# GpSimd multiplies the values by their inverse norms, between its first pattern product and the gathers

**Trace summary.** The page is one execution under the profiler, slowest core; times in us unless marked ns, Lnnn a source line. Parts: engine busy times, 40 slices in busy tenths (PEclk is TensorE's granted clock), DMA queues, the critical chain, the costliest instruction groups (busy, mean ns, idle before and its releaser), DMA issues.

```text
span 1528.3 us, 19285 instructions
## 1 busy us (share of the span) xinstructions
PE 1109.9 (73%) x5921; PEld 849.3 (56%) x5921; DVE 1269.2 (83%) x1546; ACT 792.0 (52%) x1610; POOL 765.0 (50%) x596
## 2 busy tenths in 40 slices
PE   4355696869788796866969696883977878586834
PEld 2324474747566574745747474672755657374623
DVE  4653899898997997879978979797789898799976
ACT  3424475664647474554646556373545657365321
POOL 2073424365645355375455444657614544554673
PEclk9987897989999898878979798897989989798866
DMA  7333242332415152331524233152331516242111
GB/s 213 97 100 93 54 135 59 117 105 67 145 48 170 39 156 70 107 118 53 152 66 130 76 108 103 51 166 64 111 87 56 146 38 180 56 123 79 40 41 35
DMA packets 111558, 147.37 MB, mean 96 GB/s; under 512 B 15777, under 2 KB 85089, under 8 KB 110945
## 3 DMA queue, kind: packets, MB, share of 16 engines
q1 hardware_dynamic: 102240, 125.15, 27.3%
q0 software_dynamic: 8192, 16.79, 3.4%
q10 hardware_dynamic: 1024, 4.20, 2.1%
HBM read 113.95 MB, written 32.14 MB: 96 GB/s over the span
## 4 chain that ended last, share of the span: by engine, by line
PE 48%; issue 13%; DVE 12%; POOL 12%; ACT 11%; DMA 1%; SPq 1%; ACTq 0%; DVEq 0%; POOLq 0%
PE ps_r L786 8%; PE ps_t L739 7%; PE ps_h L660 7%; PE ps_q L739 5%; PE ps_f L668 5%; PE ps_t L746 4%; POOL sqx L1259 3%; PE ps_k L726 3%; POOL rows_in L1294 3%; POOL prod L1268 3%; POOL got L1309 2%; DVE pat L1689 2%; ACT hid L1122 2%; POOL prod L1276 2%; DVE xy L1481 1%
## 5 line engine op out<-in xcount | busy, mean ns | idle before, releaser
L786 PE MATMUL ps_r<-sqx,mats 128*128 128x512 f32 x256 | 182.9, 853 | 199.5 <-POOL sqx L1259 181.1
L1276 POOL TENSOR_TENSOR prod<-expo,vT 128x512 f32<-128x512 f32 x192 | 236.9, 1266 | 137.6 <-DVE u L1689 97.7
L1268 POOL TENSOR_TENSOR prod<-kq 128x1024 f32<-128x1024 f32 x64 | 149.9, 2364 | 283.1 <-ACT kq L1057 283.0
L1122 ACT ACTIVATE hid<-ps_h,w_tile 128x128 f32<-128x128 f32 x624 | 178.5, 371 | 138.0 <-PE ps_h L660 132.1
L1689 DVE TENSOR_REDUCE pat<-prod 128x128 f32<-128x2048 f32 x96 | 217.1, 2275 | 0.6
L660 PEld LDWEIGHTS ps_h<-turned,w_tile 128*128 128x128 f32 x1248 | 172.5, 207 | 78.0 <-issue 54.2
L660 PE MATMUL ps_h<-turned,w_tile 128*128 128x128 f32 x1248 | 180.9, 292 | 37.8 <-issue 18.8
L786 PEld LDWEIGHTS ps_r<-sqx,mats 128*128 128x128 f32 x256 | 59.4, 257 | 267.3 <-POOL sqx L1259 187.2
L1259 POOL TENSOR_TENSOR sqx<-sqx,sqy 128x512 f32<-128x512 f32 x64 | 87.0, 1380 | 226.3 <-ACT sqy L1037 160.6
L1665 DVE TENSOR_TENSOR prod<-expo,ps_v 128x2048 f32<-128x2048 f32 x80 | 180.8, 2279 | 8.9 <-PE ps_t L739 5.9
L1660 DVE TENSOR_TENSOR prod<-ps_q,kq 128x1024 f32<-128x1024 f32 x128 | 150.3, 1215 | 36.4 <-PE ps_q L842 19.1
(11 more groups left out here) (265 smaller groups left out, 2075.0 us busy)
## 6 DMA issues: line engine op xcount, KB each, us to landing
w_tile<-w_cat SPq DMA_DIRECT2D x156, 514.0 KB
x_tile<-rows_in SPq DMA_DIRECT2D x156, 64.0 KB
rows_out<-turned SPq DMA_DIRECT2D x156, 64.0 KB
rows_in<-u SPq DMA_DIRECT2D x2, 2496.0 KB, 11.9
yacc<-in_L_attn_query_dram SPq DMA_DIRECT2D x16, 256.0 KB, 4.3
out_dram<-yacc SPq DMA_DIRECT2D x16, 256.0 KB, 3.2
x_sb<-in_L_attn_query_dram SPq DMA_DIRECT2D x11, 256.0 KB, 4.3
b_tile<-b_parts SPq DMA_DIRECT2D x156, 0.8 KB
```

The costliest lines, as they stand in the source:

```text
L786: nc.tensor.matmul(ps_r[:, bank, :], m, sqx[:, g, :], start=True, stop=True).then_inc(sig.sem, 1)
L1122: act.activation(hid[:, n % 2, c, :], ps_h[:, c, :], ACT.Gelu, bias=w_tile[:, n % WS, HID + HC * C + c:HID + HC * C + c + 1]).then_inc(hid ...
L1268: last = pool.tensor_tensor(set_of(2, part), q, other, ALU.mult)
L1276: last = pool.tensor_tensor(dst[:, at], w[:, at], v[:, at], ALU.mult)
```

**Timings so far.**

| What | Value |
|---|---|
| time, median of 3 runs | 1533.66 us (1532.86 to 1537.47) |
| the profiled execution's own time | 1530.29 us |
| its span | 1528.3 us |
| busy PE / DVE / ACT / POOL | 1109.9 / 1269.2 / 792.0 / 765.0 us |
| chain that ended last: PE / issue / DVE / POOL / ACT | 48% / 13% / 12% / 12% / 11% |
| mean granted TensorE clock | 0.873 of full speed |
| gather issues on POOL | 112, mean 1.15 us, most of the later ones in a step 0.94 us |
| DVE waits on PE's ps_r at line 1705 (xy) | 43.5 us in 33 waits |
| PE waits on POOL's sqx at line 786 | 181.1 us in 30 waits |

**Reference program.**

```python
def _quantum_encode(x, photonic_phases):
    norm = jnp.sqrt(jnp.sum(x * x, axis=-1, keepdims=True))
    normed = x / jnp.maximum(norm, 1e-12)
    ...
    return normed * jnp.exp(1j * phases)

qq = _quantum_encode(q, photonic_phases)
kq = _quantum_encode(k, photonic_phases)
vq = _quantum_encode(v, photonic_phases)
q_ent = _entangle(qq, entanglement_gates)
k_ent = _entangle(kq, entanglement_gates)
...
coh = jnp.exp(1j * jnp.angle(jnp.sum(vq, axis=2, keepdims=True)))
pattern = jnp.einsum('bsid,bsjd->bsij', jnp.conj(qa), ka)
...
weighted = jnp.einsum('bsij,bsjd->bsid', w.astype(jnp.complex64), vq)
```

**Patch.** The multiplication of the values by their inverse norms is taken out of DVE's `normalise` and put on GpSimd, as `normalise_values`, behind the first pattern product and ahead of the first scatters and gathers of a step. There GpSimd waits for the inverse norms. The waits that protect the buffers of vT and rnorm move with it. In step -1 it makes block 0's.

```diff
--- before.py
+++ after.py
@@ -1281,6 +1281,18 @@
                     pool.wait_ge(made.sem, made.value(k))
                     tt(sqx[:, g, :], sqx[:, g, :], sqy[:, g, :], ALU.add, summed)
 
+            def normalise_values(k):
+                pool.wait_ge(rnorm_made.sem, rnorm_made.value(k))
+                pool.wait_ge(qkv_ready.sem, qkv_ready.value(k))
+                if k >= 2:
+                    pool.wait_ge(pool_prod.sem, pool_prod.value(k - 2))
+                    pool.wait_ge(phase_ready.sem, phase_ready.value(k - 2))
+                    pool.wait_ge(v_copied.sem, v_copied.value(k - 2))
+                tt(vT[:, k % 2].rearrange("p t d j -> p t j d"),
+                   qkv[:, :, 2 * C:QKV].rearrange("p t (g d) -> p t g d", d=HD),
+                   rnorm[:].rearrange("p (t g) -> p t g", t=T)[:, :, 2 * NH:3 * NH].unsqueeze(3).to_broadcast([P, T, NH, HD]),
+                   ALU.mult, v_ready)
+
             def scatter(g, at):
                 pool.wait_ge(rows_ready.sem, rows_ready.value(g))
                 if g >= GI:
@@ -1325,6 +1337,8 @@
                 o, n = k - 1, k + 1
                 if exists(k):
                     products(k, ("pattern", 2))
+                if exists(n):
+                    normalise_values(n)
                 scatter_part(k, 0)
                 for b in gathered_at.get(k, [])[0:1]:
                     gather(b)
@@ -1536,13 +1550,12 @@
 
             def normalise(k):
                 dve.wait_ge(norm_ready.sem, norm_ready.value(k))
+                if k >= 1:
+                    dve.wait_ge(v_ready.sem, v_ready.value(k - 1))
                 dve.reciprocal(rnorm[:], norm[:]).then_inc(rnorm_made.sem, 1)
                 dve.wait_ge(rnorm_made.sem, rnorm_made.value(k))
                 if k >= 1:
                     dve.wait_ge(ct_psum.sem, ct_psum.value(k - 1))
-                if k >= 2:
-                    dve.wait_ge(pool_prod.sem, pool_prod.value(k - 2))
-                    dve.wait_ge(v_copied.sem, v_copied.value(k - 2))
                 rn = rnorm[:].rearrange("p (t g) -> p t g", t=T)
                 dve.tensor_tensor(a0[:, :, :, 0:C].rearrange("p t q (h d) -> p (t q) h d", d=HD),
                                   qkv[:, :, 0:2 * C].rearrange("p t (g d) -> p t g d", d=HD),
@@ -1550,9 +1563,6 @@
                 last_heads = qkv[:, :, 0:2 * C].rearrange("p t (q c) -> p t q c", q=2)[:, :, :, NT * HD:C]
                 last_norms = rn[:, :, 0:2 * NH].rearrange("p t (q h) -> p t q h", q=2)[:, :, :, NT]
                 tt(a0[:, :, :, C:HC1], last_heads, last_norms.unsqueeze(3).to_broadcast([P, T, 2, HD]), ALU.mult, a0_ready)
-                tt(vT[:, k % 2].rearrange("p t d j -> p t j d"),
-                   qkv[:, :, 2 * C:QKV].rearrange("p t (g d) -> p t g d", d=HD),
-                   rn[:, :, 2 * NH:3 * NH].unsqueeze(3).to_broadcast([P, T, NH, HD]), ALU.mult, v_ready)
 
             def value_phase(k):
 
```

**Predicted.** DVE was taken to bound most of a step, POOL near the middle. Routed steps +5 to +8 us, others +0 to +8, less a few us saved where DVE alone bounds, gave about +6: 1539.5 us, range 1529 to 1555.

**Effect.** New time over old: 1.0072, so slower.

| What | Before | After |
|---|---|---|
| time, median of 9 runs each | 1533.04 us (1528.55 to 1537.47) | 1544.4 us (1541.59 to 1549.96) |
| ratio to before | 1 | 1.0072, 95% interval 1.0056 to 1.0088 |
| span of the profiled execution | 1528.3 us | 1540.2 us |
| busy DVE / POOL | 1269.2 / 765.0 us | 1272.7 / 769.5 us |
| chain that ended last: PE / POOL / issue / DVE / ACT | 48% / 12% / 13% / 12% / 11% | 44% / 17% / 16% / 10% / 10% |

The account below looks back on a forecast made before the run.

Parts of the forecast that it names:

- The routed steps: In the two routed steps that also gather, 2.6 us, up to 4, are lost twice: 5 to 8 us.
- Near nothing on DVE: At DVE's a0 products beside POOL's multiplication: 1.1 us of blocking against 0.92 us saved, near zero in sum.
- The ordinary gather steps: Gathers start 5.2 us late, 2.5 us come back; the 2.7 us left meet idle times, so about nothing is lost.
- about 1 us: If POOL is the one held back, its delay passes the slack by this much in some eight gather steps.
- the slack of 2.01 + 1.63 us: Idle times further down the gather step, expected to absorb 2.7 us of delay.
- The sum, +6 us: Whole kernel: +5 to +8 us from routed steps, +0 to +8 from the others, less a few us saved.
- the sum's last term: Where DVE alone bounds, a few us are saved and subtracted from the total.
- The middle term: All steps other than the routed ones that gather: +0 to +8 us.
- The way out that was named: DVE not held up, keeping 0.92 us in ten of its steps: 9 saved against 6 lost, about 1530 us.

**Why the prediction was right, and where its sizes were off.**

**The main cause.** The kernel takes 1544.4 us instead of 1533.0, because in the two steps that both route and gather (6 and 10) POOL's in-order queue is what binds, and the change puts a wait for DVE's inverse norms and then a multiplication in front of that queue. Each of the two stretches from the reciprocal to the first sum of squares grew by 3.8 us (23.79 to 27.60 and 26.31 to 30.12), 7.6 us of the 11, and the rest of these two steps took the same time as before to 0.2 us. With the multiplication behind the gathers in these two steps alone the kernel took 1536.75 us, 6.4 us less by the ratios. With the wait alone and no work moved it took 1539.13 us, 6.3 us more than before.

**The routed steps, predicted 2.6 to 4 us each, 5 to 8 together.** Right in place, and in size at its upper end: 3.8 us each. It was said that the issues would start 5.1 us later and win 2.5 us back, by no longer running beside DVE's two-operand work. They started 6.2 us later and won 2.4 us back. The extra microsecond is the multiplication itself: it was taken at 1.3 us and took 2.16 beside a0. When POOL waited until a0 was done, it took 1.13 us.

**Near nothing on DVE, predicted as 0.92 us saved against 1.1 us of blocking in each block.** Right: the second a0 product went from 0.28 to 1.15 us in all 16 blocks, so 0.87 us is lost against 0.92 saved, and from the reciprocal to the instruction behind the multiplications DVE needs 2.99 us instead of 3.04. But this time is mostly not on the path that sets the end. When POOL waited for a0 too, a0 was back at 0.28 us everywhere and the kernel took 1546.95 us, no less than with the change.

**The ordinary gather steps, predicted at nothing, or about 1 us in each of eight if POOL is the one held back.** POOL was held back, in every block, and the slack of 2.01 + 1.63 us was just used up: 17.37 us became 17.47 in the step looked at, and the growth in the others was at most 0.5 us. The "about 1 us" does not follow from the prediction's own terms: 2.7 us of delay and 1.1 us of hold-up, less 3.64 us of slack, are 0.2 us.

**The sum, +6 us, against 11 measured (8.6 to 13.5).** The direction and the range of 1529 to 1555 us held. The step that was mis-sized is the sum's last term, "a few us saved where DVE alone bounds". No such saving shows, and by the prediction's own count of near zero on DVE it should not have been subtracted: DVE kept only 0.05 us in a block. The middle term, 0 to 8 us from the ordinary steps, came to about 1 us net in their stretches. So its middle was too high where the last term was too low, and that the sum is not further off is in part luck. Step -1 was not in the sum at all: there a0's second product ended 0.9 us later, and DVE's wait for what comes out of a0 rose from 3.53 to 4.43 us, with POOL's first sum of squares 0.8 us later. With POOL waiting for a0, that wait was 3.71 us and the 0.8 us were gone. The two steps and step -1 make 8.4 us of the 11; the stretches of three ordinary steps grew by 0.4 to 0.5 us, and one shrank by as much. How the rest divides was not isolated: between the two traces other single steps differ by up to 2.3 us, in either direction. Nor was the clock: the granted clock averaged 0.867 of full speed in the 28 runs before and 0.863 in the 9 after, and whether that adds to the time or follows from the longer waits is open. It is no part of the two stretches, which grew by what POOL did.

**The way out that was named, 1530 us if DVE is not held up.** With the multiplication behind the scatters and gathers of every step, DVE was held up and POOL waited in 4 blocks only, not in 16, and the kernel took 1532.23 us against 1532.73 (ratio 1.0001, 0.9988 to 1.0015). So DVE freed of 0.92 us in 12 blocks, with about 1.0 us added to each of the two POOL-bound steps, bought nothing that can be measured. A kernel with neither the wait nor the hold-up in any block was not run.

**What to carry to other kernels.**

Before work goes to a less busy engine, read what stands behind it in that engine's program order: here a POOL that was 50% busy had two stretches of 27 and 29 us without a gap, on which PE and DVE waited. A moved instruction brings its wait along, and the wait can cost more than the work: in the two steps that lost time the wait alone brought 2.6 of the 3.8 us. Put it where its input is long ready and its engine is idle afterwards, and count a freed microsecond only in the steps where that engine itself ends last.

**What the runs showed of the hardware.**

The multiplications of a0 on DVE and of vT on POOL, all with both inputs in SBUF, hardly overlap. POOL's took 2.16 us when it started with a0 and 1.13 us when it started after it; DVE's second a0 product took 1.15 us and 0.28 us. The first a0 product kept its 1.22 us. These durations fit an order of DVE first, POOL second, and DVE's next one third. The Trainium skill, in "SBUF — State Buffer", section "Who interferes with whom", says: the pair of ports that DVE and GpSimd share is an exclusive lock, and a DVE instruction with two SBUF inputs contends with a GpSimd instruction that reads SBUF. These durations agree.

POOL's issue of an indirect DMA takes 0.94 us beside a DVE reduction or a product read from PSUM. The first three of a step, from step 2 on, took 1.60 to 1.99 us beside DVE work on SBUF in the kernel before. POOL and then DVE there:

```profile
833.15 1.98 POOL L1309 DMA_INDIRECT got<-rows_out,row_of  x1 [0.30 <-issue]
```

```profile
832.00 2.29 DVE L1481 TENSOR_TENSOR u<-u,u_sgn 128x2048 f32<-128x2048 f32 x1
```

The product on DVE has its undisturbed 2.29 us; only the issue is stretched. The same section of that page in the Trainium skill reports a probe in which a `tensor_tensor` did not stall a DMA, and infers that it leaves free the write interface that GpSimd needs to make descriptors. Here the issue was stretched beside one, in each gather step before the change, and the first issue of the routed step with the wait alone took 1.88 us beside a0; the measurement decides. It is also why the late start cost less than it seemed: with the change the 112 gather issues took 111.0 us and not 128.6, and the 128 scatter issues 126.2 and not 138.4, since they had moved away from that work.

POOL's multiplication into vT, whose output has a stride, took 1.13 us beside a DVE reduction, less than the 1.27 us of its weighted products of the same 512 elements.
